# Turning normalised rows: TensorE's f32 transposes, or transposing loads of two 16-bit planes

**Profile.** The page is one execution under the profiler, slowest core; times in us unless marked ns, Lnnn a source line. Parts: engine busy times, 40 slices in busy tenths (PEclk is TensorE's granted clock), DMA queues, the critical chain, the costliest instruction groups (busy, mean ns, idle before and its releaser), DMA issues.

```text
span 1819.9 us, 24993 instructions
## 1 busy us (share of the span) xinstructions
PE 1787.6 (98%) x8346; PEld 1286.6 (71%) x8397; DVE 753.8 (41%) x1290; ACT 539.8 (30%) x742; POOL 217.3 (12%) x343
## 2 busy tenths in 40 slices
PE   8899999999999999999999999999999999999999
PEld 6688888888877787787778744444444444688887
DVE  5666566656743232222224022222422222275655
ACT  5654444444433332322332111112311122111110
POOL 0010101011101201110101100000000000222221
PEclk9999999999999999999999999999999999999999
DMA  6446554547734533342344799994699997577785
GB/s 241 156 155 205 171 171 152 170 139 219 237 117 139 174 115 101 137 139 88 132 145 162 176 165 181 194 216 96 130 196 185 177 182 131 183 260 254 250 271 184
DMA packets 260020, 313.75 MB, mean 172 GB/s; under 512 B 143424, under 2 KB 185536, under 8 KB 259008
## 3 DMA queue, kind: packets, MB, share of 16 engines
q1 hardware_dynamic: 229936, 219.07, 42.2%
q0 software_dynamic: 19744, 74.46, 18.2%
q10 hardware_dynamic: 10224, 18.62, 3.0%
HBM read 207.69 MB, written 107.48 MB: 173 GB/s over the span
## 4 chain that ended last, share of the span: by engine, by line
PE 96%; DVE 2%; ACT 1%; issue 1%; DMA 0%; SPq 0%; ACTq 0%; DVEq 0%
PE ps_a L1528 14%; PE ps_b L1528 12%; PE ps_c L1600 12%; PE ps_b L1612 10%; PE ps_a L1454 10%; PE ps_b L1454 9%; PE ps_a L1600 6%; PE ps_a L1644 3%; PE ps_d L1644 3%; PE ps_b L1644 3%; PE ps_c L1644 3%; PE ps_d L1428 3%; PE ps_c L1422 2%; PE ps_a L1396 1%; PE ps_c L1541 1%; PE ps_c L1542 1%
## 5 line engine op out<-in xcount | busy, mean ns | idle before, releaser
L1600 PE MATMUL ps_c<-we,rt_gt 128*128 x1125 | 305.4, 352 | 5.4 <-DVE rt_rh L1324 3.7
L1528 PE MATMUL ps_a<-xt,wu 128*128 128x512 f32 x1152 | 266.1, 390 | 0.0
L1528 PEld LDWEIGHTS ps_a<-xt,wu 128*128 128x128 f32 x1152 | 215.6, 188 | 44.7
L1528 PE MATMUL ps_b<-xt,wu 128*128 128x512 f32 x960 | 223.9, 392 | 0.0
L1528 PEld LDWEIGHTS ps_b<-xt,wu 128*128 128x128 f32 x960 | 180.7, 189 | 38.1
L1600 PE MATMUL ps_a<-we,rt_gt 128*128 x538 | 203.9, 379 | 0.0
L1612 PE MATMUL ps_b<-we,rt_ht 128*128 x842 | 195.0, 379 | 3.1 <-DVE rl_y L1330 2.0
L1600 PEld LDWEIGHTS ps_c<-we,rt_gt 128*128 128x128 bf16 x1136 | 111.1, 98 | 111.7 <-issue 4.9
L1612 PEld LDWEIGHTS ps_b<-we,rt_ht 128*128 128x128 bf16 x852 | 83.3, 98 | 99.2 <-issue 3.0
L1324 DVE TENSOR_TENSOR rt_rh<-rl_sil,ps_c 128x192 bf16<-128x192 f32 x71 | 25.1, 354 | 291.6 <-ACT rl_sil L921 291.6
L921 ACT ACTIVATE rl_sil<-ps_c 128x192 f32<-128x192 f32 (+1 forms) x142 | 58.1, 461 | 285.4 <-PE ps_a L1600 246.8
(11 more groups left out here) (224 smaller groups left out, 2343.0 us busy)
## 6 DMA issues: line engine op xcount, KB each, us to landing
we<-in_w POOLq DMA_DIRECT2D x32, 704.0 KB, 7.3
y_d<-rl_y ACTq DMA_DIRECT2D x71, 256.0 KB, 3.7
rows_xraw<-in_xt SPq DMA_DIRECT2D x32, 512.0 KB, 4.6
rows_xr<-in_x SPq DMA_DIRECT2D x32, 512.0 KB, 3.6
x_d<-rows_xr SPq DMA_DIRECT2D x32, 512.0 KB, 3.5
xt_d<-rows_x2t SPq DMA_DIRECT2D x32, 512.0 KB, 3.6
hid_xo<-x_d SPq DMA_DIRECT2D x32, 512.0 KB, 4.8
late_xd<-x_d SPq DMA_DIRECT2D x32, 512.0 KB, 4.4
```

The costliest lines, as they stand in the source:

```text
L1528: ins = eng.matmul(bank[:, i], m.wu[k][:, hw, c, :], xb[:, hx, c, :], start=first and c == 0, stop=last and c == DC - 1)
L1600: ins = eng.matmul(to, m.gt[t % GR][:, c, :], m.we[:, bass.ds(place + (c * 2 * HID + first), cols)], start=c == 0, stop=c == DC - 1)
```

**Old kernel.**

- time, median of 3 runs: 1822.24 us (1817.96 to 1825.3)
- time of the profiled execution: 1821.57 us
- its span: 1819.9 us
- PE busy: 1787.6 us (98%)
- PEld busy: 1286.6 us (71%)
- DVE busy: 753.8 us (41%)
- ACT busy: 539.8 us (30%)
- share of PE in the chain that ended last: 96%
- mean granted clock of TensorE: 0.998 of full speed
- transfers, mean: 172 GB/s

**Computes.**

```python
def reference(x, ctx, Wq, bq, Wk, bk, gate_w, w1, w2, w3, sw1, sw2, sw3, expert_bias):
    # x: (4, 1024, 1024) f32, ctx: (4, 1024, 512) f32
    q, k = ctx @ Wq.T + bq, ctx @ Wk.T + bk                      # 128 wide
    att = softmax(q @ k.T)                                       # (4, 1024, 1024)
    x = x + einsum('bln,bmn->blm', layernorm(x), att)
    xt = layernorm(x).reshape(4096, 1024)                        # the normalised rows
    scores = sigmoid(xt @ gate_w.T)
    top 2 of 8 experts of scores + expert_bias, for each row
    routed = silu(r @ w1[e].T) * (r @ w3[e].T) @ w2[e].T         # bf16, r = xt * score, 704 wide
    shared = silu(xt @ sw1.T) * (xt @ sw3.T) @ sw2.T             # f32
    return x + (shared + sum of the two routed).reshape(x.shape)
```

**Patch.** VectorE's `x2` is read as 16-bit halves. ScalarE copies the even halves and the odd halves into two planes, in `x2p`, and a DMA stores them to `x2p_d`, rows still as rows. A piece of a block is now a half of the columns of one row tile (still 128 partitions x 512 f32 once turned): a transposing load brings its two planes, 1024 16-bit columns, ScalarE copies them together into an f32 piece (`join_early`, `join_late`), and the split into high and low parts goes on from there. TensorE's turns of `x2` and their evictions are left out, as is the use of PSUM bank `pd` for them. Each of the 32 tiles now has two ScalarE copies of 512 columns for each of two halves (1024 columns a copy), and each of the 64 pieces one join.

```diff
-    xt_d = dram("xt_d", [NB, P, DC, BLK], F32)
+    x2p_d = dram("x2p_d", [NT, P, 2, 2 * (D // 2)], U16)
...
-        def xt_piece(b, c):
-            return xt_d[b][:, c, :], m.xt[b % 2][:, 0, c, :], m.xt[b % 2][:, 1, c, :]
+        def xt_piece(b, n):
+            at = [m.xt[b % 2][:, hl, 4 * (n % 2):4 * (n % 2) + 4, n // 2 * P:(n // 2 + 1) * P] for hl in (0, 1)]
+            return x2p_d[b * JT + n // 2][:, n % 2, :], at[0], at[1]
+
+        def planes(t):
+            return t[:].rearrange("p (two c) n -> p two (c n)", two=2)
+
+        def halves(t):
+            return t[:].bitcast(U16).rearrange("p (n two) -> p two n", two=2)
...
-            def store_x2t(t):
-                eng.wait_ge(s.a_x2t, t + 1)
-                eng.dma_start(xt_d[t // JT][:, :, (t % JT) * P:(t % JT + 1) * P], m.x2t[:]).then_inc(
-                    s.d_x2t[t % 2], 16)
+            def store_x2p(t):
+                eng.wait_ge(s.a_x2p, t + 1)
+                eng.dma_start(x2p_d[t], m.x2p[:].rearrange("p h two n -> p h (two n)")).then_inc(s.d_x2p[t % 2], 16)
...
+                if late[n][0] > 0:
+                    eng.dma_start(m.pl2[n % 3][:], late_piece(n)[0],
+                                  transpose=True).then_inc(s.d_s2[n % 3], 16)
+                else:
+                    eng.dma_start(m.st2[n % 3][:].rearrange("p (c n) -> p c n", n=P), late_piece(n)[0]).then_inc(
+                        s.d_s2[n % 3], 16)
...
-            def x2t_copy(t):
-                eng.wait_ge(s.p_x2t, t + 1)
+            def part_rows(t):
+                eng.wait_ge(s.v_x2, t + 1)
...
-                eng.copy(m.x2t[:], m.pd[:].rearrange("p h (c n) -> p (h c) n", n=P)).then_inc(s.a_x2t, 1)
+
+                for part in (0, 1):
+                    ins = eng.copy(
+                        m.x2p[:, :, part], m.x2[:].bitcast(U16).rearrange("p (h n two) -> p two h n", two=2, h=2)[:, part])
+                ins.then_inc(s.a_x2p, 1)
+
+            def join_early(n):
+                if early[n] == (-1, 0):
+                    eng.wait_ge(s.p_mm, 3 * BT)
+                eng.wait_ge(s.d_s1[n % 2], nth(n, 2))
+                eng.copy(halves(m.raw1[n % 2]), planes(m.pl1[n % 2])).then_inc(s.a_join, 1)
...
+            def join_late(n):
+                i = rows_late.index(n)
...
+                if i >= 2:
+                    eng.wait_ge(s.v_s2, rows_late[i - 2] + 1)
+                eng.wait_ge(s.d_s2[n % 3], nth(n, 3))
+                eng.copy(halves(m.raw2[late_joined(n) % 2]), planes(m.pl2[n % 3])).then_inc(s.a_join, 1)
...
             def late_high(n):
                 if late[n][0] > 1 and late[n][1] == 0:
                     eng.wait_ge(s.p_up, ITEMS * (late[n][0] - 1))
-                eng.wait_ge(s.d_s2[n % 3], nth(n, 3))
-                eng.copy(late_piece(n)[1], m.st2[n % 3][:]).then_inc(s.a_s2, 1)
+                if late[n][0] > 0:
+                    join_late(n)
+                    eng.wait_ge(s.a_join, late_joined(n))
+                else:
+                    eng.wait_ge(s.d_s2[n % 3], nth(n, 3))
+                eng.copy(late_piece(n)[1], late_raw(n)).then_inc(s.a_s2, 1)
...
-            def x2_turn(t):
-                eng.wait_ge(s.v_x2, t + 1)
-                eng.wait_ge(s.v_attl, min(t + 1 + AHEAD + 1, NT))
-                if t >= 1:
-                    eng.wait_ge(s.a_x2t, t)
-                turn(m.x2, s.p_x2t)
...
-                sums(t, range(4, 7))
-                if t >= 1:
-                    x2_turn(t - 1)
-                sums(t, range(7, DC)).then_inc(s.p_mm, 1)
+                sums(t, range(4, DC)).then_inc(s.p_mm, 1)
...
                     if b == 0:
                         if p == 0:
-                            x2_turn(NT - 1)
                             logits(0)
```

More of the change, by code:

```diff
@@ L12 @@
 I32 = mybir.dt.int32
+U16 = mybir.dt.uint16
 U32 = mybir.dt.uint32
@@ L87, in __init__ @@
             one(n) for n in ("v_bn2", "v_mv2", "g_ve2", "g_r2", "v_x2"))
-        self.p_x2t, self.a_x2t, self.d_x2t = one("p_x2t"), one("a_x2t"), ring("d_x2t", 2)
+        self.a_x2p, self.d_x2p, self.a_join = one("a_x2p"), ring("d_x2p", 2), one("a_join")
         self.d_s1, self.a_s1, self.v_s1 = ring("d_s1_", 2), one("a_s1"), one("v_s1")
@@ L126, in size @@
         def size(shape, dt):
-            return -(-int(np.prod(shape[1:])) * (2 if dt == BF16 else 4) // 32) * 32
+            return -(-int(np.prod(shape[1:])) * (2 if dt in (BF16, U16) else 4) // 32) * 32
         def region(name, start, room):
@@ L182, in __init__ @@
         self.xraw = [rows(f"xraw{p}", [P, DC, P], F32) for p in (0, 1)]
-        x2t_at = w + 24576
-        self.x2t = rows("x2t", [P, DC, P], F32)
+        x2p_at = w + 24576
+        self.x2p = rows("x2p", [P, 2, 2, D // 2], U16)
         self.x2 = rows("x2", [P, D], F32)
         self.xr = [rows(f"xr{p}", [P, D], F32) for p in range(3)]
-        self.res = [res0, at("res1", [P, 2, GROUP], F32R, x2t_at), at("res2", [P, 2, GROUP], F32R, x2t_at + 4096)]
+        self.res = [res0, at("res1", [P, 2, GROUP], F32R, x2p_at), at("res2", [P, 2, GROUP], F32R, x2p_at + 4096)]
         keys = region("keys", q, 28672)
@@ L201, in __init__ @@
         self.st2 = [last(f"st2_{p}", [P, BLK], F32) for p in range(3)]
+        self.pl2 = [at(f"pl2_{p}", [P, DC, P], U16, a1 + 57344 + 2048 * p) for p in range(3)]
+        self.raw2 = [at(f"raw2_{p}", [P, BLK], F32, w + 40960 + 2048 * p) for p in range(2)]
         self.lgt = last("lgt", [2 * E, BLK], F32)
@@ L204, in __init__ @@
         self.st1 = [more(f"st1_{p}", [P, BLK], F32) for p in range(2)]
+        self.pl1 = [at(f"pl1_{p}", [P, DC, P], U16, s + 4096 + 2048 * p) for p in range(2)]
+        self.raw1 = [at(f"raw1_{p}", [P, BLK], F32, a0 + 57344 + 2048 * p) for p in range(2)]
         more = region("scores", w + 38912, 1024)
@@ L321, in wu_piece @@
             cs = slice(4 * h, 4 * h + 4)
-            return (sw13[k][:, cs, :], m.wu[k][:, 0, cs, :].rearrange("p c n -> p (c n)"),
-                    m.wu[k][:, 1, cs, :].rearrange("p c n -> p (c n)"))
-        def xt_piece(b, c):
-            return xt_d[b][:, c, :], m.xt[b % 2][:, 0, c, :], m.xt[b % 2][:, 1, c, :]
+            return sw13[k][:, cs, :], m.wu[k][:, 0, cs, :], m.wu[k][:, 1, cs, :]
+        def xt_piece(b, n):
[5 more added lines that the diff above has]
+            return t[:].bitcast(U16).rearrange("p (n two) -> p two n", two=2)
         early = [(k, h) for k in (0, 1) for h in (0, 1)] + [(-1, c) for c in range(DC)] + \
@@ L349, in late_piece, with early_raw, late_raw, early_joined @@
             return wu_piece(-1 - k, h) if k < 0 else xt_piece(k, h)
+        def early_raw(n):
+            return (m.st1 if early[n][0] >= 0 else m.raw1)[n % 2][:].rearrange("p (c n) -> p c n", n=P)
+        def late_raw(n):
+            t = m.raw2[late_joined(n) % 2] if late[n][0] > 0 else m.st2[n % 3]
+            return t[:].rearrange("p (c n) -> p c n", n=P)
+        def early_joined(n):
+            return sum(k < 0 for k, _ in early[:n + 1])
+        def late_joined(n):
+            return DC + sum(k > 0 for k, _ in late[:n + 1])
         dispatched = {(b, p): () for b in range(NB) for p in range(ITEMS)}
@@ L441, in load_early @@
                     for t in range(JT):
-                        eng.wait_ge(s.d_x2t[t % 2], nth(t, 2))
-                eng.dma_start(m.st1[n % 2][:].rearrange("p (c n) -> p c n", n=P) if early[n][0] >= 0
-                              else m.st1[n % 2][:], early_piece(n)[0]).then_inc(s.d_s1[n % 2], 16)
+                        eng.wait_ge(s.d_x2p[t % 2], nth(t, 2))
+                if early[n][0] < 0:
+                    eng.dma_start(m.pl1[n % 2][:], early_piece(n)[0],
+                                  transpose=True).then_inc(s.d_s1[n % 2], 16)
+                else:
+                    eng.dma_start(m.st1[n % 2][:].rearrange("p (c n) -> p c n", n=P), early_piece(n)[0]).then_inc(
+                        s.d_s1[n % 2], 16)
             for t in range(NT):
@@ L451, in sync_program @@
                 if t >= 2:
-                    store_x2t(t - 2)
+                    store_x2p(t - 2)
                 if t >= 24:
@@ L469, in sync_program @@
                         eng.dma_start(rows_d[r:r + P, :], m.zeros[:]).then_inc(s.d_idle, 16)
-            store_x2t(NT - 2)
+            store_x2p(NT - 2)
             store_x1(NT - 1)
@@ L480, in load_late @@
                     for t in range(JT * b, JT * b + JT):
-                        eng.wait_ge(s.d_x2t[t % 2], nth(t, 2))
-                eng.dma_start(m.st2[n % 3][:].rearrange("p (c n) -> p c n", n=P) if late[n][0] < 0
-                              else m.st2[n % 3][:], late_piece(n)[0]).then_inc(s.d_s2[n % 3], 16)
+                        eng.wait_ge(s.d_x2p[t % 2], nth(t, 2))
+                if late[n][0] > 0:
[4 more added lines that the diff above has]
+                        s.d_s2[n % 3], 16)
             def load_xo(t):
@@ L520, in sync_program @@
                 load_late(n)
-            store_x2t(NT - 1)
```

(52 more changed lines are left out.)

**Predicted.** The prediction took TensorE, busy 98% of the span, to bound the kernel where the change acts. From 1822.2 us it took 28.5 us for turns and added 3.5 us for hidden-stage delays: 1797 us, range 1788 to 1813.

**Outcome.** The kernel needs nearly the same time, 0.49% more.

The changed kernel took 1829.76 us (median of 20 runs, 1820.59 to 1842.38), the kernel before 1821.41 us in 20 runs beside them. The ratio is 1.0049, 95% interval 1.0028 to 1.007: slower by about half a per cent, where 1797 us was forecast. The profiled execution of the changed kernel took 1826.08 us, its span is 1824.4 us.

What follows compares the result with a forecast made beforehand.

Steps and rivals of the forecast that it cites:

- What TensorE gives up: Attention stage, late row tiles: each turn costs TensorE about 0.89 us; all 32 go, 28.5 us, all on the path.
- ScalarE's extra work: Split and join copies, some 95 us more on an engine busy 30%; in the attention stage it fits into gaps.
- its last piece 1.4 us early: Hidden stage, before the gate: second piece lands at 620.1, is ready at 622.6, about 1.4 us before TensorE asks.
- delays from earlier pieces: Hidden stage: small delays eat some of the last piece's slack; 0.5 us for each of 7 blocks, 3.5 us.
- the case of very late loads: Hidden stage: loads land after 10.6 us, last piece 5.7 us late, item before adds about 6 us; slower, chance 0.06.
- The join: Hidden stage, ScalarE: copying a landed piece's two planes together takes 1.1 us, before high and low parts of 0.7 us each.
- the landing: Hidden stage: a transposing load lands after 3.5 us, taken between 3.1 us at best and 5.6 us in the middle.
- The strongest way to the other side: Hidden stage: loads landing after 10.6 us cost 12 us in 7 blocks, 84 us, giving 1878 us; slower, chance 0.06.

**Why the prediction was wrong.**

**The main cause.** The change took 32 f32 turns, 0.90 us each, from TensorE and lost as much again, above all at the seven gates of the hidden stage, where TensorE waited 22.2 us for pieces that came too late and then ran in part at half clock (5.2 us). They came late because the loads of an item's pieces were issued only after the product of the item before, and that loop (issue, landing, three times join and high part on ScalarE, silu, product, store, next issue) had grown longer than the matmuls beside it. In the kernel before ScalarE still waited 1.41 and 2.88 us for the matmuls in the two items that lie ahead of a gate's last pieces; in the changed kernel the matmuls were done first, and the issues came 2.0 and then 3.3 us late (11.97 and 12.20 us apart, where an item's matmuls take 10.88 us). With nothing else changed but the loads issued ahead of that product, no gate waited and the kernel took 1791.8 us in place of 1829.8 us.

**What TensorE gives up: right, in part by luck.** A turn was put at 0.89 us and 32 of them at 28.5 us, all on the path. Measured: a row tile went from 11.78 to 10.88 us, and with the gates' waits gone the kernel is 29.6 us faster than the kernel before (1791.8 against 1821.4 us; the 95% interval is 18 to 38 us). Two things that the forecast left out nearly cancel in this sum. The forecast took ScalarE's and VectorE's extra work in the attention stage to fit into the gaps, but there a wait of 2.05 us and the slower tile behind it cost 4.0 us, and the kernel with the loads issued ahead has the same slow tile (12.80 us). Against that, TensorE waited 2.0 us less at the start of the kernel, where the change touches nothing, and a wait of 1.57 us right behind the last turn is gone, with a clock of 0.64 from 534.6 to 538.0 us in the kernel before. ScalarE's extra work was put at 95 us; it is 110 us, and the kernel with the loads issued ahead, which has all of it, shows that the sum does no harm in the hidden stage.

**The step that failed.** The prediction took one item, the last before the gate, found its last piece 1.4 us early, and booked "0.5 us for each of 7 blocks" for delays from earlier pieces, 3.5 us in all. It had seen that the product releases the next issue, but used this only for the case of very late loads. The stage of the changed kernel is 28.9 us longer than with the loads issued ahead (459.2 against 430.3 us), not 3.5 us. What a loop has over the matmuls is handed to the next item. At the gate of 671 us two items made the last issue 3.3 us late, and the way from that issue to the low part took 8.7 us and not 7.3 us, since the two joins and high parts stand one behind the other on ScalarE: the 1.4 us were gone too, and TensorE waited 2.98 us. The question to put was not whether the last piece is early but whether the loop of each item is shorter than its matmuls. The trace of the kernel before had what is needed for that, ScalarE's two waits of 1.41 and 2.88 us: what three joins and the later landings add had to be held against each. From the first issue to the end of the third high part the two items went from 6.75 to 10.20 us and from 6.25 to 10.44 us, 3.5 and 4.2 us more.

**The sizes.** The join was put at 1.1 us, from an eviction of as many columns, and takes 1.35 us; the landing at 3.5 us, and it is 4.3 us. With three joins in an item the first alone is 0.75 us of the loop, the second 0.8 us. Without these 1.55 us the loops, which ran 2.0 and 1.3 us over, would have been 0.4 us over and 0.2 us under; that is an estimate, no run has these sizes. So the loop crossed its limit by the sizes of these two terms, and the forecast had not looked at that limit. Each half of the change is nearly free alone: with plain loads under the joins the kernel took 1797.0 us, and with transposing loads and no joins 1797.1 us. That the first of these is the forecast time is chance. Moving the joins to VectorE, where they take 0.755 us and overlap the high parts, gave 1803.3 us.

**What was not foreseen.** After three of the seven waits TensorE's granted clock stood at 0.5, 1.2 GHz, for 3.4, 5.1 and 2.6 us, and these gates took 5.27, 6.03 and 4.99 us in place of 3.69 us: 5.2 us. The Trainium skill, "TensorE: Matmul & The Clock Gate", What's actually happening, says that the throttled state is the default and that activity releases it; the trace agrees, with the clock at 0.50 after waits of 5.06, 3.88 and 3.11 us and back at 1.00 once matmuls had run.

**The rival named.** The strongest way to the other side was the right mechanism with the wrong condition: it was thought to need landings of 10.6 us and to cost 84 us. It needed 4.3 us and 1.35 us joins, and cost 29 us.

**What stays open.** The profiled execution of the changed kernel is 4.5 us longer than that of the kernel before (1826.08 against 1821.57 us), and that lies in the routed stage, which takes 532.8 us (1040.2 to 1573.0) against 527.4 us before (1041.1 to 1568.5). One wait there, 3.4 us before 1201.6 us, and the matmuls behind it (clock 0.60 until 1205.8 us) make up most of the difference of 5.4 us. The change touches nothing in that stage, and what this wait was for isn't shown; with the loads issued ahead the stage took 527.6 us, with the joins on VectorE 527.5 us, and with plain loads, where one wait of 5.5 us stands at the same line of the kernel, 534.2 us. The medians are 8.4 us apart. The mean granted clock of the changed kernel was 0.987 to 0.996 in its 20 runs, 0.992 in the profiled one; the three runs at 0.987 took 1835.5 to 1840.9 us, the six at 0.992 and more 1820.6 to 1829.5 us. So other executions probably had more stretches at half clock than the profiled one; no trace shows them.

**What to carry to other kernels.**

When work is moved off the bounding engine onto others, look for the loop that ties the others' work to the bounding engine's pace (here: load issued after the last product, landing, conversion, activation, product) and compare its length, with everything that is added, with one period of the bounding engine. Its spare can be read from the trace: it is the time that the engine in the loop waits for the bounding engine, item by item (1.41 and 2.88 us here, against 3.5 and 4.2 us added). Slack in the last member of such a loop is no slack if the loop itself is at its limit, and costs that are free one at a time are not free together. The cure is then to break the loop, by issuing the loads before the wait that closes it, sooner than to shorten its parts.

**What the runs showed of the hardware.**

- The same number of 16-bit columns costs ScalarE 1.047 us when it reads every second half and writes a plane without gaps, and 1.352 us when it reads planes and writes every second half. VectorE does the latter in 0.755 us.
- A transposing load of 256 KB holds SyncE's queue 1.25 to 1.29 us in the hidden stage (medians of the runs), a plain one of the same size 0.38 us.
- The length of TensorE's wait alone does not tell whether half clock follows. After waits of 5.06, 3.88 and 3.11 us at the gates it did, for 3.4, 5.1 and 2.6 us, and after waits of 1.61 to 2.98 us it did not; but after a wait of 2.05 us in the attention stage it did too, with the clock at 0.50 from 448.4 to 451.0 us, 1.6 us after the matmuls had resumed.
